# One transfer moved to ScalarE's queue, and bulk loads reordered behind it, in a transformer block on 8 cores

## The chip, the cores and the metric

The kernel runs on the 8 NeuronCores of one Trainium2 chip, in two dies of four. Every core has its own TensorE (PE), VectorE (DVE), ScalarE (ACT), GpSimd (POOL) and SyncE (SP), and 16 DMA engines. The metric is the device time of the slowest core, in microseconds (us), as the median of several runs.

## The reference

The input x is 2 sequences of 2048 tokens with 256 features. Four residual layers follow each other, each on a layer-normalised input; only the first mixes tokens.

```python
x = x + attn_a(layernorm(x))   # 16 heads of 16, causal, spectral-normalised W_qkv and W_proj
x = x + ffn(layernorm(x))      # 8 experts of 256 hidden units, top 2 by softmax, and a shared expert of 512
x = x + attn_b(layernorm(x))   # x * softplus(x W1' + b1) * sum(B * C)
x = x + ffn(layernorm(x))      # the same weights again

# attn_a
att = einsum('bhqd,bhkd->bhqk', q, k) * hd ** -0.5
att = where(causal == 0, big_neg, att)
att = softmax(att, axis=-1)            # exp(att - row maximum) / sum
x   = einsum('bhqk,bhkd->bhqd', att, v)
```

The row maximum of each query, which the softmax subtracts, is what the change is about.

## The kernel before, in words

Four cores share a sequence: core r takes the queries r, r+4, r+8, ... (512 of them) and all 2048 keys up to them. All of the attention is computed in pairs of high and low parts of 32 bit numbers, so queries and keys take 98 rows of a tile: 96 of split features, then two rows that do bookkeeping by the same product. In `kp` (keys) row 96 masks keys that a core must not see, and row 97 is all ones. In `qp` (queries) row 96 is ones, and row 97, `MROW`, is zero until the negated maxima are written into it; from then on the product of `kp` and `qp` is score minus maximum.

*Prologue, to about 88 us.* The inputs are normalised, projected and split. Keys and queries go out to DRAM (`k_split`, `q_split`) and come back in the layout of `kp` and `qp`. The 16 heads form four groups of four (`NG`, `HPG`), each with its slice of `kp` and one of three buffers `qp[g % 3]`. For group 0 the maxima are computed: 40 products (`max_item`, line 954) into three PSUM banks, reduced by DVE (lines 1278 and 1281) into `part`, gathered into `mneg`, transposed by PE (line 945), and copied by ACT into `mneg_t` (`transposed_max`, line 752). SP then issues the transfer of `mneg_t` into row `MROW` of `qp` (`max_rows`, line 500), 8 KB, which signals `s_m[g]`.

*Groups 0 to 3.* `scores` (line 972) starts a group with a wait for `s_m[g]`. A group has 16 steps of 128 keys each. In a step PE makes the scores of four heads, ACT takes the exponential (lines 774 and 769), POOL masks the diagonal (line 638), and two steps later PE multiplies by the values (line 989). Between these a table made at build time (`SLOTS`) places the maxima products of the next group, one to four to a step: those of group 1 begin in the prologue, those of group 2 in step 11 of group 0, and the "turn" of group 1 (transpose, copy, transfer) falls in step 12 of group 0. The other groups follow the same pattern.

*Weights.* `wd` (the gate layer) and ten experts of 768 KB are loaded whole and split into high and low parts by ACT and POOL, one piece to a step (`PREP`, line 692 on ACT, line 580 on POOL): `wd` in steps 2 and 3 of group 0, the six pieces of expert 0 in steps 4 to 9, the first piece of expert 1 in step 10, the others later. ACT waits for the load (`s_wdr`, `s_we[e]`) in front of a piece and takes its instructions in the order written.

*After that* the output projection, and 40 expert units in four passes with the gate layer between them.

*SP's queue* sets the order of all transfers: SP takes its list in the order written, waits included. In front of the change's place it sends keys 1 (three transfers of 512 KB), waits until the split keys and queries are stored, and sends queries 1 (six of 64 KB, line 452).

Of the kernel before, what the change touches and what calls it, by code (L numbers as in the profile page):

```python
# [6 lines left out]
P = 128  # L7
B, N, D = 2, 2048, 256
# [5 lines left out]
CH = 512  # L14
TPC = CH // P
QT = QN // P
KCH = N // CH
KT = N // P
EXP = 8
# [14 lines left out]
HPG = 4  # L34
NG = H // HPG
# [3 lines left out]
MROW = PROW + 1  # L39
ROWS = MROW + 1  # L40
# [25 lines left out]
RING = 3  # L66
# [61 lines left out]
def query_place(h):  # L128

    return h % 2 * (HPG // 2) + h // 2  # L130


def heads(s):
    return slice(s * HPG // 2, (s + 1) * HPG // 2)


def maxes_before(i):
    return sum(b != "turn" for _, b in STREAM[:i])
# [16 lines left out]
HT = QT // 2  # L155
# [22 lines left out]
def build(nc, xk_in, xq_in, krow_in, live_in, wqkv_in, uqkv_in, sqkv_in, wproj_in, uproj_in, sproj_in,  # L178
          wffn_in, wd_in, b13_in, b2_in, gb_in, bd_in, out):
    f32, f32r, bf16 = mybir.dt.float32, mybir.dt.float32r, mybir.dt.bfloat16  # L180
# [9 lines left out]
    with ctx:  # L190
        def sb(name, shape, dt=f32, stack=ctx):
            return stack.enter_context(nc.sbuf_tensor(name, shape, dt))

        def sem(name):
            return ctx.enter_context(nc.semaphore(name))
# [13 lines left out]
        b13 = sb("b13", [P, 2, NE * KC])  # L209
        gb = sb("gb", [P, HT, EXP])  # L210
# [27 lines left out]
        mneg_t = sb("mneg_t", [HPG * QT, P], f32r)  # L238
# [4 lines left out]
        def two(stack, name, raw_shape, dt_raw=f32, dt=f32r):  # L243

            at = ExitStack()
            raw = at.enter_context(nc.sbuf_tensor(f"{name}_raw", raw_shape, dt_raw))
            at.close()
            return raw, stack.enter_context(nc.sbuf_tensor(f"{name}_lo", raw_shape, dt))
# [3 lines left out]
        wd_raw, wd_lo = two(ctx, "wd", [P, KC, GW])  # L252
# [17 lines left out]
        kp = sb("kp", [P, NPAIR, N], f32r, keys)  # L270
# [15 lines left out]
        qp = [sb(f"qp{i}", [P, HPG, QN], f32r, quer) for i in range(RING)]  # L286
# [45 lines left out]
        for e in (7, 8, 0, 1):  # L332
# [24 lines left out]
        s_wk, s_wr, s_u, s_sigma, s_live, s_ffnc, s_bias, s_row, s_krow = (  # L357
            sem(n) for n in ("s_wk", "s_wr", "s_u", "s_sigma", "s_live", "s_ffnc", "s_bias", "s_row", "s_krow"))
# [7 lines left out]
        s_k, s_khi, s_klo, s_vp, s_ve = (sem(n) for n in ("s_k", "s_khi", "s_klo", "s_vp", "s_ve"))  # L366
        s_kst = [sem(f"s_kst{i}") for i in range(KST)]
        s_kl = [sem(f"s_kl{c}") for c in range(KCH)]
        s_kg = [sem(f"s_kg{g}") for g in range(NG)]
        s_ql = [sem(f"s_ql{g}") for g in range(NG)]  # L370
        s_m = [sem(f"s_m{g}") for g in range(NG)]
        s_s1, s_mx, s_pm, s_mt, s_mts = (sem(n) for n in ("s_s1", "s_mx", "s_pm", "s_mt", "s_mts"))
# [5 lines left out]
        s_wdr, s_pwh, s_pwl = sem("s_wdr"), sem("s_pwh"), sem("s_pwl")  # L378
# [33 lines left out]
        def _(sp):  # L412
# [33 lines left out]
            def load_queries(g):  # L446
                sp.wait_ge(s_qzero, 2 * min(g, RING - 1) + 2)
                for s in range(2):
                    for n, part_ in enumerate(Q_PARTS):
                        src = q_s[part_, g * HPG * HD:(g + 1) * HPG * HD, :].rearrange("(r s f) t -> s f r t", s=2, f=HD)[s]  # L450
                        r0 = PAIR * n + HD * s
                        sp.dma_start(qp[g % RING][r0:r0 + HD, heads(s), :].bitcast(f32), src).then_inc(s_ql[g], 16)

            def load_keys(g, cols, done):
                rows, pairs = slice(g * HPG * HD, (g + 1) * HPG * HD), slice(g * HPG // 2, (g + 1) * HPG // 2)
                for n, part_ in enumerate(K_PARTS):
                    src = k_s[part_, rows, cols].rearrange("(r q) t -> q r t", q=PAIR)
                    sp.dma_start(kp[PAIR * n:PAIR * (n + 1), pairs, cols].bitcast(f32), src).then_inc(done, 16)
# [25 lines left out]
            for i in range(NSEQ * KC - KST, NSEQ * KC):  # L484
                stored(i)
            load_queries(1)
            for g in range(2, NG):
                load_keys(g, slice(0, N), s_kg[g])
                if g < RING:
                    load_queries(g)  # L490
            sp.dma_start(b13[:, :, :], b13_in).then_inc(s_ffnc, 16)
            sp.dma_start(gb[:, :, :], gb_in[None, None, :].to_broadcast([P, HT, EXP])).then_inc(s_ffnc, 16)
            sp.dma_start(wd_raw[:, :, :], wd_in).then_inc(s_wdr, 16)

            def load_expert(e):
                sp.dma_start(wraw[e][:, :, :, :].rearrange("p q k n -> p (q k n)"), wffn_in[e]).then_inc(s_we[e], 16)

            def max_rows(g):
                sp.wait_ge(s_mts, g + 1)
                sp.dma_start(qp[g % RING][MROW:ROWS, :, :].rearrange("o h (i q) -> o (h i) q", q=P).bitcast(f32),  # L500
                             mneg_t[:, :].bitcast(f32)).then_inc(s_m[g], 16)

            def sums_out(g):
                sp.wait_ge(s_oc, g + 1)
                if g > 0:
                    sp.wait_ge(s_rg, g * HPG * 16)
                for h in range(HPG):
                    sp.dma_start(dsum[32 * h:32 * h + 32, :], osb[32 * h + HD:32 * h + HD + 1, :].rearrange(
                        "o (s t) -> o s t", s=32)).then_inc(s_dg, 16)

            def sums_back(g):
                sp.wait_ge(s_rd, g + 1)
                if g > 0:
                    sp.wait_ge(s_sh, g)
                for h in range(HPG):
                    sp.dma_start(rden[32 * h:32 * h + 1, :].rearrange("o (s t) -> o s t", s=32),
                                 dsum[32 * h:32 * h + 32, :]).then_inc(s_rg, 16)


            sp.wait_ge(s_tr, NSEQ)  # L520
            load_expert(0)
            max_rows(0)
            sp.wait_ge(s_vp, KCH * 2)
            load_expert(1)
            max_rows(1)
            for g in range(NG - 1):

                sp.wait_ge(s_s2, (g + 1) * KT * 2)
                if g == 0:
                    load_queries(NG - 1)  # L530
                if g < NG - 2:
                    sums_out(g)
                for e in KEYS_FREE[g]:
                    load_expert(e)
                if g < NG - 2:
                    sums_back(g)
                if g + 2 < NG:
                    max_rows(g + 2)

            sp.wait_ge(s_s2, NSTEP * 2)  # L540
            load_expert(6)
# [132 lines left out]
        def _(act):  # L674
# [52 lines left out]
            for n in range(NSEQ):  # L727
                for m in range(KC):
                    act.wait_ge(s_k, n * KC + m + 1)
                    i = n * KC + m  # L730
# [15 lines left out]
            def transposed_max(i):  # L746
                g = STREAM[i][0]
                if g > 0:

                    act.wait_ge(s_m[g - 1], 16)  # L750
                act.wait_ge(s_mt, g + 1)
                act.activation(mneg_t[:, :], ring[i % RING][0:HPG * QT, 0:P], ACT.Copy).then_inc(s_mts, 1)

            def last_high(half):
                cols = slice(half * HALF, (half + 1) * HALF)
                act.wait_ge(s_am, NG + half)
                act.activation(ah[NG - 1][:, cols], rdb[:, cols], ACT.Copy).then_inc(s_ah, 1)

            transposed_max(STREAM.index((0, "turn")))

            act.wait_ge(s_sig, 16)
            for k in range(NSTEP):
# [18 lines left out]
                g, at = k // KT - 1, k % KT  # L781
# [34 lines left out]
            for u in range(NU):  # L816
# [7 lines left out]
                for k in range(KC):  # L824
                    i = act.activation(sil[u % 2][:, k, :], ps2[u % 2][:, 0, k * HALF:(k + 1) * HALF], ACT.Silu,  # L825
                                       bias=b13[:, 0, KC * e + k:KC * e + k + 1])
# [29 lines left out]
        def _(pe):  # L856
# [77 lines left out]
            def max_item(i):  # L934
                g, b = STREAM[i]
                psum = ring[i % RING]
                if i >= RING:

                    if STREAM[i - RING][1] == "turn":
                        pe.wait_ge(s_mts, STREAM[i - RING][0] + 1)  # L940
                    else:
                        pe.wait_ge(s_mx, maxes_before(i - RING) + 1)
                if b == "turn":
                    pe.wait_ge(s_pm, g + 1)
                    pe.transpose(psum[0:HPG * QT, 0:P], mneg[:, :], ident[:, :]).then_inc(s_mt, 1)
                    return
                s, c, h = BANKS[b]
                if b == 0:
                    pe.wait_ge(s_ql[g], 2 * len(Q_PARTS) * 16)
                if g == 0:  # L950
                    pe.wait_ge(s_kl[c], len(K_PARTS) * 16)
                elif b == 0:
                    pe.wait_ge(s_kg[g], len(K_PARTS) * 16)
                pe.matmul(psum[:, :], qp[g % RING][0:ROWS, query_place(h), s * P:(s + 1) * P],  # L954
                          kp[0:ROWS, (HPG * g + h) // 2, c * CH:(c + 1) * CH], start=True, stop=True).then_inc(s_s1, 1)

            def scores(k, r):
                g, j = divmod(k, KT)
# [55 lines left out]
            def max_and_norm(i):  # L1014
                max_item(i)
                if i in SIG_BACK:
                    back_product(SIG_BACK[i])
                if i in SIG_PE:
                    sig_steps[SIG_PE[i]]()
# [604 lines left out]
```

## Time and profile before

| | |
|---|---|
| median of 3 runs (lowest, highest) | 435.92 us (434.48, 436.74) |
| profiled execution: span of the slowest core, core 4 | 432.6 us |
| spans of the 8 cores | 424.0 to 432.6 us |
| busy: PE, DVE, ACT, POOL | 89%, 63%, 50%, 34% |
| chain that ended last: PE, DVE, DMA, issue, ACT | 71%, 10%, 8%, 4%, 4% |
| of these, the transfers qp<-mneg_t | 4% |
| HBM read, written | 20.56 MB, 5.78 MB |

Of the profiled execution the page gives the span, from the first to the last instruction, and no time around it; the runs are timed from outside, so the median lies 3.3 us above the span. The chain is followed back from the last instruction, at each step to what released it. A bracket at a row's end is the idle time of the engine ahead of it, and what ended that. "Us to landing" runs from the issue of a transfer to the arrival of its data.

### The profile page before, as it was taken

The numbers are of one execution on the slowest core, as the hardware profiler recorded it, in microseconds if no ns is written. First come the engines' busy times: TensorE is split into PE (matmuls) and PEld (weight loads), VectorE is DVE, ScalarE is ACT, GpSimd is POOL, SyncE is SP. The second block draws the span as 40 slices with busy tenths as digits, with TensorE's granted clock in tenths as the row PEclk, the third lists the DMA queues.
The fourth block names the chain that finished last, engine by engine and source line by source line (L and its number), as shares of the span: only waits on it lengthen the run. The fifth ranks groups of instructions, "written<-read, shape, count | busy, mean of one in ns | idle before, by whom it ended". The sixth has DMA issues, their size and how long they took to land.

```text
span 432.6 us, 7561 instructions; the slowest of 8 cores (424.0 to 432.6 us)
## 1 busy us (share of the span) xinstructions
PE 384.7 (89%) x2838; PEld 312.5 (72%) x2838; DVE 273.1 (63%) x660; ACT 216.1 (50%) x381; POOL 147.9 (34%) x213
## 2 busy tenths in 40 slices
PE   1583999816999999999998889999999999999996
PEld 1462779405556556555667889999999999999995
DVE  2764677923888898893244887556883759555343
ACT  3563431003776767777774744354545264453331
POOL 3553033400451353363164961014142323323231
PEclk9998899555999999999999989999999999999999
DMA  7757659993001200204008000000000000000000
GB/s 195 181 116 226 139 131 245 188 192 148 1 2 37 75 1 2 77 1 148 2 2 306 1 2 1 2 2 2 0 2 2 0 2 0 2 2 26 2 0 24
DMA packets 13735, 26.87 MB, mean 62 GB/s; under 512 B 3035, under 2 KB 7476, under 8 KB 13108
## 3 DMA queue, kind: packets, MB, share of 16 engines
q1 hardware_dynamic: 13700, 26.40, 23.7%
q8 instruction: 22, 0.36, 0.4%
q14 instruction: 13, 0.11, 0.1%
HBM read 20.56 MB, written 5.78 MB: 61 GB/s over the span
## 4 chain that ended last, share of the span: by engine, by line
PE 71%; DVE 10%; DMA 8%; issue 4%; ACT 4%; SPq 2%; POOL 0%; DVEq 0%; ACTq 0%; POOLq 0%
PE ps L972 10%; PE bank L954 10%; PE ps L859 8%; PE ps L860 8%; PE ps L861 8%; PE bank L989 7%; PE bank L859 5%; PE bank L860 5%; PE bank L861 5%; DMA qp<-mneg_t 4%; DMA key_rows<-krow_in 2%; DMA live<-live_in 2%; PE bank L1136 1%; DVE hf L1521 1%; PE bank L996 1%
## 5 line engine op out<-in xcount | busy, mean ns | idle before, releaser
L859 PE MATMUL ps<-xtf,whi 128*128 128x256 f32 x320 | 91.6, 286 | 0.3 <-DVE hf L1521 0.3
L860 PE MATMUL ps<-xtf,whi 128*128 128x256 f32 x320 | 91.0, 284 | 0.0
L861 PE MATMUL ps<-xtf,w_lo 128*128 128x256 f32 x320 | 90.9, 284 | 0.0
L671 POOL TENSOR_TENSOR hh<-hf,hh 128x512 fp32r<-128x512 f32 x30 | 39.4, 1312 | 118.3 <-ACT hh L835 118.3
L1281 DVE TENSOR_REDUCE part<-bank 128x1 f32<-128x512 f32 x96 | 61.9, 685 | 26.0 <-PE bank L954 25.8
L954 PE MATMUL bank<-kp,qp 98*128 98x512 f32 x160 | 69.4, 469 | 8.7 <-issue 6.9
L972 PE MATMUL ps<-qp,kp 98*128 98x256 f32 (+8 forms) x256 | 63.9, 343 | 14.2 <-DMA qp<-mneg_t 13.6
L774 ACT ACTIVATE pr<-ps,exp_scale 128x1024 f32<-128x1024 f32 (+7 forms) x64 | 55.8, 925 | 33.0 <-PE ps L972 32.8
L972 PEld LDWEIGHTS ps<-qp,kp 98*128 98x128 f32 x256 | 44.2, 196 | 34.1 <-issue 21.6
L859 PEld LDWEIGHTS ps<-xtf,whi 128*128 128x128 f32 x320 | 61.9, 193 | 0.9 <-DVE hf L1521 0.7
L860 PEld LDWEIGHTS ps<-xtf,whi 128*128 128x128 f32 x320 | 61.9, 194 | 0.0
L861 PEld LDWEIGHTS ps<-xtf,w_lo 128*128 128x128 f32 x320 | 61.8, 193 | 0.0
L1521 DVE SCALAR_TENSOR_TENSOR hf<-ps,b,sil 128x256 f32<-128x256 f32 x80 | 34.9, 478 | 39.2 <-PE ps L861 26.2
L835 ACT ACTIVATE hh<-hf 128x512 fp32r<-128x512 f32 x40 | 25.3, 632 | 65.9 <-DVE hf L1521 65.9
L954 PEld LDWEIGHTS bank<-kp,qp 98*128 98x128 f32 x160 | 32.3, 209 | 29.4 <-DVE part L1281 10.8
L638 POOL TENSOR_SCALAR_AFFINE_SELECT pr<-pr 128x128 f32<-128x128 f32 x64 | 20.8, 325 | 92.3 <-ACT pr L774 72.5
L1278 DVE CUSTOM_DVE_ANT_0 bank<-bank,mask_max 128x512 f32<-128x512 f32 x64 | 43.1, 711 | 9.2 <-PE bank L954 8.8
L1440 DVE SCALAR_TENSOR_TENSOR x<-bank,gate,x 128x256 f32<-128x256 f32 x80 | 34.9, 477 | 20.9 <-PE bank L861 20.8
L580 POOL TENSOR_TENSOR w_lo<-w_raw,whi 128x256 fp32r<-128x256 f32 x60 | 44.5, 758 | 10.3 <-ACT whi L692 10.1
L859 PE MATMUL bank<-whi,hh 128*128 128x256 f32 x160 | 47.0, 294 | 0.4 <-DVE x L1440 0.4
L825 ACT ACTIVATE sil<-ps,b 128x256 f32<-128x256 f32 x80 | 33.3, 467 | 26.4 <-PE ps L861 26.2
L860 PE MATMUL bank<-w_lo,hh 128*128 128x256 f32 x160 | 45.5, 285 | 0.0
(201 smaller groups left out, 649.0 us busy)
## 6 DMA issues: line engine op xcount, KB each, us to landing
w_raw<-wffn_in SPq DMA_DIRECT2D x10, 768.0 KB, 5.9
kp<-k_split SPq DMA_DIRECT2D x9, 512.0 KB, 14.0
k_split<-kst SPq DMA_DIRECT2D x8, 512.0 KB, 5.9
xs<-xk_in SPq DMA_DIRECT2D x4, 512.0 KB, 8.8
kp<-k_split SPq DMA_DIRECT2D x12, 128.0 KB, 3.6
qp<-q_split SPq DMA_DIRECT2D x24, 64.0 KB, 4.6
q_split<-kst SPq DMA_DIRECT2D x2, 512.0 KB, 5.2
wq<-wqkv_in SPq DMA_DIRECT2D x3, 256.0 KB, 7.3
```

The costliest lines, as they stand in the source:

```text
L580: pool.tensor_tensor(piece_of(wlo, wd_lo, piece), piece_of(wraw, wd_raw, piece), piece_of(whi, wd_hi, piece).bitcast(f32), ALU.subtract).t ...
L671: pool.tensor_tensor(hh[u % HRING][1][:, :, :], hf[u % 2][:, :, :], hh[u % HRING][0][:, :, :].bitcast(f32), ALU.subtract).then_inc(s_hlo, 1)
L774: act.activation(pr[k % PRING][:, 2 * r:2 * r + 2, w0:CH], ps2[r][:, :, w0:CH], ACT.Exp, scale=exp_scale[:, 0:1]).then_inc(s_ex2, 1)
L859: pe.matmul(out_ap, lh, rh, start=start, stop=False)
L860: pe.matmul(out_ap, lh, rl, start=False, stop=False)
L861: return pe.matmul(out_ap, ll, rh, start=False, stop=stop)
L954: pe.matmul(psum[:, :], qp[g % RING][0:ROWS, query_place(h), s * P:(s + 1) * P], kp[0:ROWS, (HPG * g + h) // 2, c * CH:(c + 1) * CH], star ...
L972: mm = pe.matmul(to, kp[0:ROWS, HPG // 2 * g + r, j * P:(j + 1) * P], qp[g % RING][0:ROWS, query_place(2 * r + s), c0:CH], start=True, sto ...
L1278: dve.tensor_tensor_reduce(out=ring[i % RING][:, :], in0=ring[i % RING][:, :], in1=mask_max[:, :], scale=1.0, scalar=-3e38, op0=ALU.add, o ...
L1281: dve.tensor_reduce(part[g % 2][:, h, s, c:c + 1], ring[i % RING][:, :], AX.X, ALU.max).then_inc(s_mx, 1)
L1440: i = dve.scalar_tensor_tensor(xs_, py[u % 2][:, t * D:(t + 1) * D], gate[ph % 2][:, t, e:e + 1], xs_, ALU.mult, ALU.add)
L1521: i = dve.scalar_tensor_tensor(hf[u % 2][:, k, :], ps2[u % 2][:, 1, k * HALF:(k + 1) * HALF], b13[:, 1, KC * e + k:KC * e + k + 1], sil[u ...
```

## The change

ACT now issues the transfer of `mneg_t` itself, right behind the copy, in `transposed_max`; `max_rows` and its four calls on SP are gone. SP waits for the first of these transfers to land (`s_m[0]`), and then sends what stood ahead of it: `wd`, expert 0, keys 2, queries 2, keys 3, expert 1, and the small `b13` and `gb`. The maxima products read 97 rows of `qp` and `kp`, without `MROW`.

```diff
@@ SP
             load_queries(1)
-            for g in range(2, NG):
-                load_keys(g, slice(0, N), s_kg[g])
-                if g < RING:
-                    load_queries(g)
-            sp.dma_start(b13[:, :, :], b13_in).then_inc(s_ffnc, 16)
-            sp.dma_start(gb[:, :, :], gb_in[None, None, :].to_broadcast([P, HT, EXP])).then_inc(s_ffnc, 16)
-            sp.dma_start(wd_raw[:, :, :], wd_in).then_inc(s_wdr, 16)
...
-            def max_rows(g):
-                sp.wait_ge(s_mts, g + 1)
-                sp.dma_start(qp[g % RING][MROW:ROWS, :, :].rearrange("o h (i q) -> o (h i) q", q=P).bitcast(f32),
-                             mneg_t[:, :].bitcast(f32)).then_inc(s_m[g], 16)
...
+            sp.wait_ge(s_m[0], 16)
             sp.wait_ge(s_tr, NSEQ)
+            sp.wait_ge(s_vp, KCH * 2)
+            sp.dma_start(wd_raw[:, :, :], wd_in).then_inc(s_wdr, 16)
             load_expert(0)
-            max_rows(0)
-            sp.wait_ge(s_vp, KCH * 2)
+            for g in range(2, NG):
+                load_keys(g, slice(0, N), s_kg[g])
+                if g < RING:
+                    load_queries(g)
             load_expert(1)
-            max_rows(1)
+            sp.dma_start(b13[:, :, :], b13_in).then_inc(s_ffnc, 16)
+            sp.dma_start(gb[:, :, :], gb_in[None, None, :].to_broadcast([P, HT, EXP])).then_inc(s_ffnc, 16)
             for g in range(NG - 1):
...
                 if g < NG - 2:
                     sums_back(g)
-                if g + 2 < NG:
-                    max_rows(g + 2)
@@ ACT
                 act.activation(mneg_t[:, :], ring[i % RING][0:HPG * QT, 0:P], ACT.Copy).then_inc(s_mts, 1)
+                act.wait_ge(s_mts, g + 1)
+                act.dma_start(qp[g % RING][MROW:ROWS, :, :].rearrange("o h (i q) -> o (h i) q", q=P).bitcast(f32),
+                              mneg_t[:, :].bitcast(f32)).then_inc(s_m[g], 16)
@@ PE
-                pe.matmul(psum[:, :], qp[g % RING][0:ROWS, query_place(h), s * P:(s + 1) * P],
-                          kp[0:ROWS, (HPG * g + h) // 2, c * CH:(c + 1) * CH], start=True, stop=True).then_inc(s_s1, 1)
+                pe.matmul(psum[:, :], qp[g % RING][0:MROW, query_place(h), s * P:(s + 1) * P],
+                          kp[0:MROW, (HPG * g + h) // 2, c * CH:(c + 1) * CH], start=True, stop=True).then_inc(s_s1, 1)
```

On SP, from the loads of group 1 on to the end of group 0 (`w0_raw` is expert 0's tile, `qp0` the query buffer of group 0; - is before, + the change; line numbers are each kernel's own):

```order
 L458 DMA kp<-k_split 32x2x2048 x3
 L452 DMA qp1<-q_split 16x2x512 x6
+L511 DMA wd_raw<-wd_in 128x592
+L489 DMA w0_raw<-wffn_in 128x1536
 L458 DMA kp<-k_split 32x2x2048 x3
 L452 DMA qp2<-q_split 16x2x512 x6
 L458 DMA kp<-k_split 32x2x2048 x3
-L491 DMA b13<-b13_in 128x40
-L492 DMA gb<-gb_in 128x2x8
-L493 DMA wd_raw<-wd_in 128x592
-L496 DMA w0_raw<-wffn_in 128x1536
-L500 DMA qp0<-mneg_t 1x16x128
```

The keys and queries of groups 2 and 3, `wd` and expert 0 stood ahead of the first `mneg_t` transfer. That transfer has left SP, the wait for it stands between `qp1` and `wd_raw`, and `wd` and expert 0 now come in front of the keys.

On ACT, steps 9 to 13 of group 0, before:

```order
L692 ACTIVATE whi0<-w0_raw 128x256
L769 ACTIVATE pr1<-ps2_0,exp_scale 128x4x192
L692 ACTIVATE whi1<-w1_raw 128x256
L769 ACTIVATE pr2<-ps2_1,exp_scale 128x4x160
L769 ACTIVATE pr0<-ps2_0,exp_scale 128x4x128
L752 ACTIVATE mneg_t<-bank5 16x128
L769 ACTIVATE pr1<-ps2_1,exp_scale 128x4x96
```

and now:

```order
L684 ACTIVATE whi0<-w0_raw 128x256
L764 ACTIVATE pr1<-ps2_0,exp_scale 128x4x192
L684 ACTIVATE whi1<-w1_raw 128x256
L764 ACTIVATE pr2<-ps2_1,exp_scale 128x4x160
L764 ACTIVATE pr0<-ps2_0,exp_scale 128x4x128
L744 ACTIVATE mneg_t<-bank5 16x128
L746 DMA qp1<-mneg_t 1x16x128
L764 ACTIVATE pr1<-ps2_1,exp_scale 128x4x96
```

The transfer for group 1 stands between the copy and the exponential of step 13 (`pr1<-ps2_1`, 128x4x96); the first piece of expert 1 (`whi1`) keeps its place behind the exponential of step 10.

## Rows read from the trace of the kernel before

**Rows 1.** the chain that ended last: start, length (us), what
```profile
84.85 16.36 DMA qp<-mneg_t
```

**Rows 2.** tile mneg_t: min/median/max ns, and its transfers to landing
```profile
L752 ACT ACTIVATE mneg_t<-bank x4: 250/258/266, 84.6 to 193.4; 16x128 fp32r<-16x128 f32 x4
...
DMA to landing us min/median/max: 1.8/1.8/16.4
```

**Rows 3.** SP's queue, 60 to 132 us: start, length (us), line, transfer, count
```profile
70.66 2.68 SPq L452 DMA_DIRECT2D qp<-q_split  x6
...
80.86 0.34 SPq L496 DMA_DIRECT2D w_raw<-wffn_in  x1
84.85 0.56 SPq L500 DMA_DIRECT2D qp<-mneg_t  x1
85.46 0.57 SPq L496 DMA_DIRECT2D w_raw<-wffn_in  x1
131.44 0.51 SPq L500 DMA_DIRECT2D qp<-mneg_t  x1
```

**Rows 4.** PE timeline: start, length, line, shape, count, [idle before <-releaser]
```profile
84.73 3.02 PE L954 MATMUL bank<-kp,qp 98*128 98x512 f32 x5 [0.20 <-DVE part L1278]
101.35 1.19 PE L972 MATMUL ps<-qp,kp 98*128 98x512 f32 x2 [13.60 <-DMA qp<-mneg_t]
...
107.78 0.65 PE L972 MATMUL ps<-qp,kp 98*128 98x448 f32 x2
...
129.82 0.40 PE L954 MATMUL bank<-kp,qp 98*128 98x512 f32 x1
...
135.19 0.73 PE L972 MATMUL ps<-qp,kp 98*128 98x512 f32 x2
...
139.60 0.57 PE L972 MATMUL ps<-qp,kp 98*128 98x448 f32 x2
```

**Rows 5.** issues at 70.6–73.4, 85.4–86.2, and all: count, size, us to landing
```profile
qp<-q_split SPq DMA_DIRECT2D x6, 64.0 KB, 6.5
...
w_raw<-wffn_in SPq DMA_DIRECT2D x1, 768.0 KB, 17.5
...
w_raw<-wffn_in SPq DMA_DIRECT2D x10, 768.0 KB, 5.9
```

**Rows 6.** section 2 of the page: GB/s in 40 slices of 10.8 us
```profile
GB/s 195 181 116 226 139 131 245 188 192 148 1 2 37 75 1 2 77 1 148 2 2 306 1 2 1 2 2 2 0 2 2 0 2 0 2 2 26 2 0 24
```

**Rows 7.** ACT's timeline, 100 to 140 us
```profile
110.26 0.45 ACT L692 ACTIVATE wd_hi<-wd_raw 128x296 fp32r<-128x296 f32 x1
...
115.60 0.42 ACT L692 ACTIVATE whi<-w_raw 128x256 fp32r<-128x256 f32 x1
...
128.02 0.41 ACT L692 ACTIVATE whi<-w_raw 128x256 fp32r<-128x256 f32 x1
...
131.16 0.25 ACT L752 ACTIVATE mneg_t<-bank 16x128 fp32r<-16x128 f32 x1
132.04 0.58 ACT L769 ACTIVATE pr<-ps,exp_scale 128x384 f32<-128x384 f32 x1 [0.63 <-PE ps L972]
```

**Rows 8.** stretches: busy us (count) of PE, PEld, DVE, ACT, POOL; PEclk; DMA; GB/s
```profile
72.00:74.00 2.00, 2.00 (x17) 1.89 (x15) 1.66 (x5) 0.00 (x0) 0.00 (x0) 0.95 0.98 200
...
78.00:80.00 2.00, 2.00 (x5) 1.01 (x5) 1.88 (x5) 0.00 (x0) 0.00 (x0) 0.50 1.12 189
...
106.00:108.00 2.00, 2.00 (x6) 1.59 (x6) 1.27 (x3) 1.84 (x2) 0.00 (x0) 0.51 0.00 0
108.00:110.00 2.00, 2.00 (x14) 0.96 (x13) 2.00 (x4) 1.76 (x3) 0.31 (x1) 1.00 0.00 0
```

**Rows 9.** the cores, and what core 7 waited for at line 972
```profile
core 4: 432.6 us, clock 0.944
...
core 7: 429.1 us, clock 0.946
...
  DMA qp<-mneg_t: 14.1, 1
```

## The prediction

> **What bounds the kernel now.** I read the chain of waits first. By the page, TensorE carries 71% of it, so what TensorE waits for is what counts. One link stands out: the transfer of mneg_t into qp, 16.36 us long, from 84.85 us [rows 1]. Then the transfers of that tile: four of them, three land in about 1.8 us, one takes 16.4 [rows 2]. Then SP's queue, to see why: the slow one is the first, for head group 0, issued at 84.85 behind expert 0's weights (80.86) and the loads ahead of those; the second, at 131.44, has nothing ahead of it [rows 3]. Its data are not late: ScalarE's copy starts at 84.6 and takes 0.26 [rows 2], and SP issues at once. Then TensorE's timeline: its last prologue product ends at 84.73 + 3.02 = 87.75, and the first scores start at 101.35, after 13.60 us idle whose releaser is this transfer [rows 4]. So the bound here is the order of transfers in one queue: 8 KB wait behind megabytes that nobody needs yet.
>
> From 101.35 on TensorE is the limit. In group 0 ScalarE waits for line 972's scores between its exponentials, 0.63 us ahead of step 13 for example [rows 7].
>
> **The change, part by part.**
>
> *First transfer.* The loads that stood ahead now come after it. What is left ahead on SP are the keys and queries of group 1. Queries 1 are issued from 70.66 to 73.34; the middle one starts about 71.9 and lands 6.5 us later, at 78.4 [rows 3, 5]. So nothing is in flight when ScalarE issues at about 84.9. I take the landing of the three undisturbed transfers, 1.8 us: 86.7. That is before TensorE ends its prologue at 87.75, so the whole wait of 13.60 us goes and the scores start at 87.75. The issue from ScalarE's queue is not in the trace; below, it could cost nothing more than SP's 0.56 us; above, a first transfer on that queue could take as long as an expert load, 5.9 us [rows 5], and land at 90.8, which would leave 10.5 of the 13.6. I take 1.8, since the same bytes go to the same place. **Term: -13.6.**
>
> *Issue on ScalarE, four times.* Each costs ScalarE the issue, 0.51 to 0.56 us on SP [rows 3], and a wait for its own 0.25 us copy. The first falls while ScalarE has nothing to do. For group 1 the copy ends at 131.41, and the next exponential starts at 132.04 after an idle 0.63 us [rows 7]: the issue fits. If that cover were gone, TensorE would wait for step 13's exponential, at most 0.56 each, 1.7 for three. A gain below zero is out: SP issued promptly as well. **Term: 0, bound +1.7.**
>
> *Loads behind the transfer.* SP now waits for the first transfer to land (86.7), then issues wd, expert 0, keys 2, queries 2, keys 3, expert 1, b13 and gb. Who needs them, counted from the start of the scores and shifted by 13.6: wd at 110.26, now 96.7; expert 0 at 115.60, now 102.0; keys and queries 2 with the first maxima product of group 2 at 129.82, now 116.2; expert 1 at 128.02, now 114.4, the earliest piece that is far back in the queue [rows 4, 7].
>  - wd and expert 0 are first. An expert takes 5.9 us [rows 5], so even the second should be down by about 86.7 + 0.8 (two issues) + 5.9 + 2 for wd's 296 KB = 95.4: 6.6 us early.
>  - The six large loads are, by the shapes in SP's list, 296 + 768 + 1536 + 384 + 1536 + 768 KB = 5.41 MB. Before, the same set (with the two tiny ones) went from queries 1's landing at 78.4 to expert 1's at 85.46 + 17.5 = 103.0, 24.6 us or 220 GB/s [rows 3, 5]. With 1.8 us ahead for the first landing: 86.7 + 1.8 + 24.6 = 113.1 for expert 1, 1.3 us ahead of need. Keys and queries 2 are 3.0 of the 5.4 MB: 86.7 + 1.8 + 13.6 = 102.1, 14 us ahead.
>  - At the page's slower slices, 188 GB/s [rows 6], expert 1 lands at 86.7 + 1.8 + 28.8 = 117.3, 2.9 us late. ScalarE would stall in front of step 11's exponential, and TensorE a step later. I take the measured 24.6 for the same set, so no stall. **Term: 0, bound +2.9.**
>
> *Transfers for groups 1 to 3.* They were issued at once and landed in 1.8 us (131.44 to 133.24), 1.95 us before group 1's scores at 135.19 [rows 2 to 4]. The loads are over by the shifted 117.8. SP loses three waits, and what stood behind them (sums, experts 2 to 5) waits for later events of its own. **Term: 0.**
>
> *97 rows instead of 98 in the maxima products.* A product streams 512 columns either way. **Term: 0.**
>
> *Clock.* [...] The first two steps took 107.78 - 101.35 = 6.43 us, against 139.60 - 135.19 = 4.41 for those of group 1 at the full clock [rows 4], although group 1's carry more products: at least 2.0 us, and half of 6.6, 3.3, at most. The clock had fallen already at about 73.9, in front of the wait, and stayed low while TensorE was shown busy (2.00 of 2.00 us at 78 to 80) [rows 8]. So I let the same slow start come at 87.75. **Term: 0, bound -3.3.**
>
> Sum: -13.6, with ends at -16.9 and -5.9 (3.1, 1.7 and 2.9 given back). The profiled execution's span is 432.6 us; it becomes 419.0. Is core 4 still the slowest? Core 7, the next, loses a wait of 14.1 from 429.1 [rows 9], 415.0, so yes; and where another core ends last the gain is about its own wait. The runs' median of 435.92 lies 3.3 above the span: 419.0 + 3.3 = **422.3**.
>
> **Rivals.**
> 1. *The clock rises sooner.* The gap of 13.6 us disappears, and TensorE goes from the prologue's products straight into the scores. [...] It gives 2.0 to 3.3 more: 419.0 to 420.3. Chance 0.13.
> 2. *Expert 1's weights become the wait.* The margin is 1.3 us; rival 1 would eat it. At 188 GB/s, 2.9 late: 425.2. If the loads took half as long again as before (36.9 us, an estimate of mine from the 24.6), expert 1 lands at 125.4, 11 late: 433.3. For it: all cores load at once, now beside their own compute. Against: they did so before as well, at 220 GB/s. Chance 0.11, of which 0.02 end within half a percent of no change.
> 3. *Slower: the clock stays low through group 0.* Without a break between prologue and scores, TensorE, which was granted half clock for 14 us of the prologue though shown busy, goes on at half. Place: the 27.4 us from 107.78 to 135.19. Price: between the 46% by which the two slow steps exceeded the two fast ones (6.43 / 4.41), 12.6 us, and a full doubling, 27.4. It decides against the change where it costs over 13.6, that is where all of group 0 stays low and TensorE has no slack: up to 435.9 - 13.6 + 27.4 = 449.7. Against: with the same products the clock came back 6.6 us into the group. Chance 0.03.
>
> That the first transfer would still be late (something else in front of it) has 0.01: nothing else is issued in the 10 us before.
>
> **How the numbers follow.** The forecast, 422.3, has 0.72, between 420.5 and 424.5 with ScalarE's issue and the runs' own scatter. Half a percent, 2.2 us, is about what a measurement of this kernel can tell from no change. Faster by more than that: 0.72 + 0.13 + 0.09 + 0.01 = 0.95; within: 0.02; slower: 0.03. The range of 418.5 to 428.0 takes in rival 1 whole, and rival 2 up to some 6 us of stall; it leaves out rival 2's tail and rival 3, under 1 in 10. The sum's upper end, 435.9 - 5.9 = 430.0, needs three unlikely bounds at once; any two of them, at most 6.0, reach 428.3.
>
> **What would show it.** In the changed profile: the first mneg_t transfer issued by ScalarE near 84.9 and landing within about 2 us; TensorE's wait for it gone, the first scores at about 87.8; wd, expert 0 and the keys issued from 86.7 on, and transfers busy until about 113; ScalarE's conversion of expert 1 near 114 without a wait for a transfer; group 0's step time and the low clock's 6.6 us as before; everything after it shifted by 13.6. Wrong would be a wait of ScalarE for w_raw or wd_raw, a wait of TensorE for kp or qp in group 0, idle TensorE ahead of step 13, or a clock that stays at half past 100 us.

## The result, and the profile after

The changed kernel takes 422.4 us, the median of 4 runs (420.52 to 423.67); the kernel before beside it takes 436.33. The ratio is 0.9695, with a 95% interval of 0.9659 to 0.9732. The forecast was 422.3. In a later set of runs the changed kernel took 421.1, ratio 0.9676 (0.9614 to 0.9739). A few executions here and below fell in a slower state (in one of 463.04 us of the kernel before, the cores of one die show a granted clock of 0.81 to 0.86, those of the other 0.95): they stand in the medians, and the ratios leave them out (without one of 467.89 us the kernel before takes 435.92 us, and the gain is 13.5). The profiled execution took 422.28 us with a span of 420.6, so only 1.7 lie around the span, not 3.3.

The slowest core is now core 1. Tile `mneg_t` on that core (the changed kernel's lines are 5 to 8 lower than before's), which answers to [rows 2]:

```profile
L744 ACT ACTIVATE mneg_t<-bank x4: 252/260/267, 87.5 to 182.5; 16x128 fp32r<-16x128 f32 x4
L746 ACTq DMA_DIRECT2D qp<-mneg_t x4: 510/518/605, 87.8 to 182.8; - x4
...
who waited for it (us, times):
  ACT ah L779: 0.6, 1
...
DMA to landing us min/median/max: 1.8/1.8/1.8
```

All four transfers land in 1.8 us. TensorE is no longer among those who wait for this tile. SP's queue, with start, length, line, transfer and count:

```profile
72.83 2.62 SPq L452 DMA_DIRECT2D qp<-q_split  x6
89.70 0.36 SPq L511 DMA_DIRECT2D wd_raw<-wd_in  x1
90.10 0.43 SPq L489 DMA_DIRECT2D w_raw<-wffn_in  x1
90.57 1.51 SPq L458 DMA_DIRECT2D kp<-k_split  x3
92.13 2.85 SPq L452 DMA_DIRECT2D qp<-q_split  x6
95.02 1.36 SPq L458 DMA_DIRECT2D kp<-k_split  x3
96.83 0.35 SPq L489 DMA_DIRECT2D w_raw<-wffn_in  x1
```

Against [rows 3], 14 us pass between queries 1 and the next issue, and `wd` goes out at 89.70, when the maxima rows (issued by ACT at 87.84) have landed. TensorE's timeline of the same stretch, which answers to [rows 4]:

```profile
87.71 3.02 PE L949 MATMUL bank<-kp,qp 97*128 97x512 f32 x5 [0.20 <-DVE part L1273]
90.52 1.06 PE L967 MATMUL ps<-qp,kp 98*128 98x512 f32 x2
...
96.42 0.58 PE L967 MATMUL ps<-qp,kp 98*128 98x448 f32 x2
...
124.16 0.72 PE L967 MATMUL ps<-qp,kp 98*128 98x512 f32 x2
```

The five products of 3.02 us are the same, and the scores follow with no idle bracket, where 13.60 us stood. Group 1 starts 33.64 us after group 0; before, it was 33.84. ScalarE's timeline, the rows that answer to [rows 7]:

```profile
98.90 0.46 ACT L684 ACTIVATE wd_hi<-wd_raw 128x296 fp32r<-128x296 f32 x1
...
104.48 0.42 ACT L684 ACTIVATE whi<-w_raw 128x256 fp32r<-128x256 f32 x1
...
116.98 0.41 ACT L684 ACTIVATE whi<-w_raw 128x256 fp32r<-128x256 f32 x1
...
120.12 0.25 ACT L744 ACTIVATE mneg_t<-bank 16x128 fp32r<-16x128 f32 x1
120.40 0.51 ACTq L746 DMA_DIRECT2D qp<-mneg_t  x1
121.04 0.58 ACT L764 ACTIVATE pr<-ps,exp_scale 128x384 f32<-128x384 f32 x1 [0.66 <-PE ps L967]
```

No bracket names a weight load on this core. The issue for group 1 ends at 120.91, and the exponential of step 13 still waits for scores, with 0.66 us idle credited to line 967 (0.63 before): the issue is hidden. The stretches around the clock's rise, in the columns of [rows 8]:

```profile
88.00:90.00 2.00, 2.00 (x5) 0.86 (x4) 1.76 (x6) 0.00 (x0) 0.31 (x1) 0.50 0.02 4
...
94.00:96.00 2.00, 2.00 (x7) 1.65 (x6) 1.81 (x4) 1.03 (x2) 0.32 (x1) 0.51 1.03 300
96.00:98.00 2.00, 1.96 (x9) 1.21 (x7) 1.70 (x4) 1.88 (x3) 0.31 (x1) 1.00 1.08 217
```

The granted clock is still half (0.50) when the scores start, and full (1.00) from 96, 5.5 us into the group (6.6 before).

The same three distances on all eight cores, taken from each core's timelines and span (range over the cores):

| us | before | after |
|---|---|---|
| copy of group 0's maxima (ACT) to first scores (PE) | 11.4 to 17.3 | 2.98 to 2.99 |
| first scores to those of group 1 | 33.0 to 33.8 | 32.9 to 33.7 |
| from there to the end of the span | 296.0 to 297.5 | 296.0 to 297.8 |

Only the first line moves by more than its own scatter. On core 4, the slowest before, it goes from 16.79 to 2.98, by 13.8 us, and the span of that core from 432.6 to 418.9, by 13.7. Averaged over the cores the line falls by 11.3 us (from 14.3) and the span by 10.3. The metric gains more than the average, because it counts the slowest core, and that one had nearly the longest wait. Now the distance is the same on every core, and the slowest is the one whose copy comes last, core 1 at 87.54 (core 4 before: 84.56).

### The profile page after: what moved, and what is told of

The parts are those of the page before. It is cut to its first block, busy times and chain, and to the rows that moved or that the text cites. A ratio compares the mean times of both kernels' runs of the same rounds, so it can differ in the third digit from the quotient of the medians.

```text
span 420.6 us, 7562 instructions; the slowest of 8 cores (414.1 to 420.6 us)
## 1 busy us (share of the span) xinstructions
PE 386.0 (92%) x2838; PEld 315.4 (75%) x2838; DVE 274.5 (65%) x660; ACT 215.5 (51%) x381; POOL 148.3 (35%) x213
## 4 chain that ended last, share of the span: by engine, by line
PE 72%; DVE 13%; DMA 6%; ACT 5%; issue 3%; SPq 1%; POOL 0%; DVEq 0%; ACTq 0%
PE bank L949 11%; PE ps L967 10%; PE ps L854 8%; PE ps L855 8%; PE ps L856 8%; PE bank L984 7%; PE bank L854 5%; PE bank L855 5%; PE bank L856 5%; DMA k_split<-kst 2%; ACT pr L769 2%; DMA xs<-xk_in 2%; DMA q_split<-kst 1%; DVE stats L1185 1%; DVE bank L1273 1%
## 5 line engine op out<-in xcount | busy, mean ns | idle before, releaser
L949 PE MATMUL bank<-kp,qp 97*128 97x512 f32 x160 | 69.6, 470 | 8.9 <-DMA qp<-q_split 7.2
L769 ACT ACTIVATE pr<-ps,exp_scale 128x1024 f32<-128x1024 f32 (+7 forms) x64 | 55.7, 924 | 17.7 <-PE ps L967 17.3
L967 PE MATMUL ps<-qp,kp 98*128 98x256 f32 (+8 forms) x256 | 63.0, 339 | 0.7 <-ACT pr L769 0.5
L949 PEld LDWEIGHTS bank<-kp,qp 97*128 97x128 f32 x160 | 32.4, 210 | 29.8 <-DVE part L1276 10.8
L820 ACT ACTIVATE sil<-ps,b 128x256 f32<-128x256 f32 x80 | 33.3, 467 | 26.4 <-PE ps L856 26.2
```

Source lines behind the costliest of these rows:

```text
L769: act.activation(pr[k % PRING][:, 2 * r:2 * r + 2, w0:CH], ps2[r][:, :, w0:CH], ACT.Exp, scale=exp_scale[:, 0:1]).then_inc(s_ex2, 1)
L949: pe.matmul(psum[:, :], qp[g % RING][0:MROW, query_place(h), s * P:(s + 1) * P], kp[0:MROW, (HPG * g + h) // 2, c * CH:(c + 1) * CH], star ...
L967: mm = pe.matmul(to, kp[0:ROWS, HPG // 2 * g + r, j * P:(j + 1) * P], qp[g % RING][0:ROWS, query_place(2 * r + s), c0:CH], start=True, sto ...
```

## The experiments

Times are medians; each set had the kernel before beside it (435.1, 435.6 and 435.8 us in the three sets).

**1. Which half makes the gain.** The change has two halves: another issuing queue, and another order. `queue_alone` moves only the issue to ScalarE; `order_alone` leaves it on SP, and puts it ahead of the loads.

`queue_alone`, against the kernel before (all calls of `max_rows` go from SP, ScalarE's `transposed_max` gets the two lines of the change, and TensorE reads 97 rows as there):

```diff
-            max_rows(0)
...
+                act.wait_ge(s_mts, g + 1)
+                act.dma_start(qp[g % RING][MROW:ROWS, ...], mneg_t).then_inc(s_m[g], 16)
```

`order_alone`, against the kernel before, in SP's queue (the lists in brackets stand for the loads in their order; the maxima products keep their 98 rows, and SP does not wait for the landing):

```diff
-            (keys 2, queries 2, keys 3, b13, gb, wd, expert 0)
             max_rows(0)
-            (expert 1)
+            (wd, expert 0, keys 2, queries 2, keys 3, expert 1, b13, gb)
             max_rows(1)
```

> The first half of the change alone: ScalarE issues the maxima rows on its own queue, but all loads stay ahead of it on SP as before (expert 1 too is now in flight before it). Theory (order of the transfers makes the gain, the issuing queue none): the 8 KB still land behind the loads, some 14 to 18 us after the issue, TensorE waits about 13 us, and the time is that of before, 434 to 438 us. Rival (the second queue is served in turn with the first): the 8 KB land 2 to 5 us after the issue, TensorE waits 0 to 2.5 us, and the time is within 2.5 us of the changed kernel, 422 to 425 us.

Measured: 428.94 us (428.37 to 431.32), ratio 0.9851 (0.9792 to 0.991): 6 us, somewhat under half of the gain. Neither side had that. Tile `mneg_t`, and a row each of SP's queue and of TensorE's timeline, on its slowest core:

```profile
L745 ACTq DMA_DIRECT2D qp<-mneg_t x4: 511/518/597, 87.5 to 189.7; - x4
...
DMA to landing us min/median/max: 1.8/1.8/9.8
```

```profile
81.50 1.42 SPq L496 DMA_DIRECT2D w_raw<-wffn_in  x2
```

```profile
97.46 1.19 PE L966 MATMUL ps<-qp,kp 98*128 98x512 f32 x2 [7.08 <-DMA qp<-mneg_t]
```

Issued at 87.49, 6 us behind two experts, the 8 KB land at 97.3, before `wd` (issued 80.58, landed 20.5 later, at 101.1) and before the experts (22.6 to landing; expert 1 too is now ahead of it), and about with keys 3 (78.7 plus 18.8). So on this core it overtakes the transfers issued last, not those issued earlier. On all eight cores it took 8.9 to 9.8 us and TensorE waited 6.2 to 7.1. Over the cores the landing fell from between 10.9 and 16.8 us before to between 8.9 and 9.8, with the loads still ahead: the 8 KB were carried between the loads, and the other queue saved more than the time of an issue (0.51 to 0.60 us). Why it is 9 us on every core was not settled.

> The second half alone: SP issues the first maxima rows itself, ahead of the loads, which follow in the changed order without a wait for the landing; the later maxima rows stay on SP. Theory (order makes the gain): the first transfer lands in 1.8 to 2.5 us, no wait of TensorE for it, time 421 to 424 us, as the changed kernel. Rival (SP's queue is needed free, or ScalarE's own issue is what helps): TensorE still waits over 5 us, time over 427 us.

Measured: 420.59 us (419.89 to 421.87), ratio 0.9659 (0.9595 to 0.9723); all four transfers land in 1.7 to 1.9 us, and no core's TensorE waits for one. On the slowest core, a row of tile `mneg_t`, two of SP's queue, and the first scores, which follow with no idle bracket:

```profile
DMA to landing us min/median/max: 1.7/1.8/1.8
```

```profile
85.56 0.56 SPq L493 DMA_DIRECT2D qp<-mneg_t  x1
86.22 0.51 SPq L516 DMA_DIRECT2D wd_raw<-wd_in  x1
```

```profile
88.26 1.05 PE L972 MATMUL ps<-qp,kp 98*128 98x512 f32 x2
```

The order alone gives the whole gain. ScalarE's own queue adds nothing that can be measured, and neither does SP's wait for the landing: `wd` goes out 0.66 us behind the 8 KB here, before they have landed.

**2. 97 rows or 98.**

`rows98`, against the change:

```diff
-                pe.matmul(psum[:, :], qp[g % RING][0:MROW, ...], kp[0:MROW, ...])
+                pe.matmul(psum[:, :], qp[g % RING][0:ROWS, ...], kp[0:ROWS, ...])
```

> The changed kernel with 98 instead of 97 rows in the maxima products, as before. Theory (a product costs its columns, not its rows): 470 ns a product as with 97 rows, time the same as the changed kernel within 1 us (421.5 to 423.5 us). Rival (a row more costs something): 160 products, each over 5 ns longer, time up by 0.8 us or more.

Measured: 422.16 us (419.32 to 423.74). The product costs the same, 470 ns; the groups by line, with 98 rows:

```profile
L949 PE MATMUL bank<-kp,qp 98*128 98x512 f32 x160 | 69.5, 470 | 9.1 <-issue 7.4 <-DVE part L1273 0.9 <-DVE part L1276 0.6
```

and in the changed kernel, with 97:

```profile
L949 PE MATMUL bank<-kp,qp 97*128 97x512 f32 x160 | 69.6, 470 | 8.9 <-DMA qp<-q_split 7.2 <-DVE part L1273 0.9 <-DVE part L1276 0.6
```

With its columns the cost does change: the scores' products, all of 98 rows, take 473 ns with 512 columns and 304 with 256 (means in the changed kernel).

**3. What a late expert 1 costs.** The forecast had left 1.3 us between the load and its use.

`e1_late`, against the change:

```diff
+            sp.wait_ge(s_s2, 2 * 11)
             load_expert(1)
```

> The changed kernel with expert 1's load held on SP until the scores of step 10 of group 0 are made, so that it lands some 5.6 us after them, about 4.8 us after ScalarE wants its first piece. Theory (ScalarE takes its list in order, so its stall reaches TensorE a step later): TensorE idle 4 to 5 us in steps 11 to 13, time up by 3.5 to 5 us, 426 to 427.5 us. Rival (slack between ScalarE and TensorE hides it): under 1.5 us more, below 424 us.

Measured: 431.26 us (429.69 to 432.55), 9 us more than the change, although the stall is of the size that was set. On the slowest core, ScalarE's timeline, then TensorE's, then stretches of 2 us:

```profile
118.73 0.42 ACT L685 ACTIVATE whi<-w_raw 128x256 fp32r<-128x256 f32 x1 [4.44 <-DMA w_raw<-wffn_in]
```

```profile
119.88 0.50 PE L968 MATMUL ps<-qp,kp 98*128 98x256 f32 x2 [2.69 <-ACT pr L765]
```

```profile
118.00:120.00 2.00, 0.12 (x1) 0.12 (x2) 0.00 (x0) 1.27 (x3) 0.78 (x2) 1.00 0.08 9
120.00:122.00 2.00, 2.00 (x14) 1.24 (x15) 0.76 (x2) 1.12 (x3) 0.66 (x3) 0.61 0.02 4
122.00:124.00 2.00, 2.00 (x14) 1.38 (x13) 0.87 (x2) 0.47 (x1) 0.17 (x1) 0.50 0.00 0
136.00:138.00 2.00, 2.00 (x11) 0.54 (x9) 1.35 (x3) 1.85 (x3) 0.28 (x1) 0.62 0.08 11
138.00:140.00 2.00, 2.00 (x12) 1.43 (x8) 1.27 (x5) 0.60 (x1) 0.76 (x2) 1.00 0.28 38
```

ScalarE stalls 4.44 us and TensorE 2.69. Then TensorE's clock falls to half (0.50) at about 120.5 and stays there to about 137.5, through the end of group 0 and the start of group 1, although TensorE is at work again. It does so on all eight cores of this execution, for 17.1 to 20.5 us. TensorE's idle time after the stall is 1.40 to 2.69 us over the cores, where 4 to 5 were expected, and ScalarE's longest stall in group 0 is 3.2 to 4.4. Averaged over the cores, group 0 takes 38.0 us, 4.5 more than in the changed kernel, and the stretch from group 1 to the end 302.3, 5.7 more. So of some 10 us only 1.4 to 2.7 are TensorE's idle time; most of the rest goes with the half clock. The fall is not certain: in four of the other seven executions one core has a span of 415 to 418 us at a mean clock of 0.962 to 0.966, as in the changed kernel.

**4. Expert 1 first.** `e1_first`, against the change, moves its load ahead of the keys; `again` is the changed kernel once more beside it.

```diff
             load_expert(0)
+            load_expert(1)
             for g in range(2, NG):
...
-            load_expert(1)
```

> The changed kernel with expert 1's load directly behind expert 0's, ahead of the keys of groups 2 and 3. Theory (expert 1 lands just about when ScalarE wants it, and waits of 0.7 to 1.2 us on some cores are the whole of what is left there): ScalarE's waits for expert weights vanish on all cores, keys 2 still land over 8 us ahead of need, time 0 to 1 us less than the changed kernel run beside it. Rival (the keys of group 2 become late and TensorE waits for kp): more than 1 us slower.

> The changed kernel once more, as a yardstick for the other runs of this set: 421 to 424 us, ratio to before 0.966 to 0.973.

Measured: 421.3 us (420.81 to 423.35) for e1_first, ratio 0.9692 (0.9648 to 0.9736), against 421.1, ratio 0.9676, for the changed kernel beside it: no difference that can be measured. Group 0 takes 33.4 to 33.7 us on e1_first's cores, the changed kernel's 32.9 to 33.7. No core of e1_first waits for expert 1 in group 0, where cores 2, 4 and 6 of the changed kernel waited 1.2, 0.8 and 0.7 us; TensorE's timelines of those three show no idle bracket in that group, so these waits were hidden. Not every wait of ScalarE for weights went: six cores of e1_first still wait 0.2 to 0.9 us at 163 to 167 us for expert 3, which is loaded after group 1 (0.2 to 0.7 on three cores of the changed kernel).

**5. More work for TensorE ahead of the scores.** Rival 1 of the prediction said that the clock might rise sooner. It did not by itself, so two kernels give TensorE more to do: the last 14 (or 28) maxima products of the prologue are made twice into the same bank. `warm_tail`, against the change, in TensorE's `max_item` (`warm_more` has 21 in place of 35):

```diff
+                again = 2 if 35 <= i < PROLOGUE else 1
...
-                pe.matmul(psum[:, :], ...).then_inc(s_s1, 1)
+                for _ in range(again):
+                    mm = pe.matmul(psum[:, :], ...)
+                mm.then_inc(s_s1, 1)
```

> The changed kernel with the last 14 maxima products of the prologue (the last 9 of them and those before them from the 36th on) made twice into the same bank, so that TensorE works more while VectorE sets the pace. Theory (the half clock at the start of group 0 costs 2.0 to 3.3 us and comes from how little TensorE does at the end of the prologue): the clock rises before or at the start of the scores, the first two steps take 4.4 to 5 us in place of 6.4, time 1.5 to 3 us less than the changed kernel. Rival (the clock follows something else, or the doubled products hold the prologue up): clock as before, time 0 to 3 us more.

> As warm_tail, with the last 28 maxima products of the prologue made twice, which begins before the clock falls. Theory: the clock does not fall in the prologue or comes back well before the scores; the prologue's small products too run at the full clock; time 2 to 5 us less than the changed kernel. Rival: the added 14 products at 0.2 to 0.43 us each lie on TensorE's path in the prologue, up to 6 us more.

Measured: 428.1 us (421.59 to 430.39) and 431.19 us (429.32 to 437.86). warm_more is slower than the changed kernel beside it (421.1). warm_tail is not so in every execution: two of six took 421.59 and 422.47 us, four took 427.24 to 430.39. In each of those four, one to three cores, of either die, have spans of 425 to 429 us, and the others at most 420.3. But the clock did rise sooner, as the theory had it. warm_tail's slowest core, stretches of 2 us, then its ScalarE:

```profile
84.00:86.00 2.00, 1.76 (x7) 1.03 (x5) 1.83 (x10) 0.00 (x0) 0.69 (x3) 0.88 0.02 4
86.00:88.00 2.00, 1.40 (x5) 0.68 (x5) 2.00 (x9) 0.27 (x1) 2.00 (x1) 1.00 0.00 0
...
122.00:124.00 2.00, 2.00 (x15) 1.18 (x14) 1.39 (x2) 0.47 (x1) 0.58 (x2) 0.51 0.00 1
138.00:140.00 2.00, 2.00 (x8) 1.73 (x8) 1.33 (x5) 0.39 (x1) 0.00 (x0) 0.73 0.51 124
```

```profile
118.83 0.42 ACT L684 ACTIVATE whi<-w_raw 128x256 fp32r<-128x256 f32 x1 [3.82 <-DMA w_raw<-wffn_in]
```

The clock is back at 84.5, before the scores at 90.33, and the first two steps take 3.95 us (90.33 to 94.28) in place of 5.90. Now expert 1 is wanted sooner than it lands: ScalarE waits 3.82 us, and the clock falls from 122 to 139, as in experiment 3. The span of this core is 428.3, 8.5 over the next. TensorE was idle for 2.06 us there. On cores 2 and 6 ScalarE waited 2.87 and 3.05 us, and TensorE 1.12 and 1.30; they kept their clock, and have spans of 416.2 and 418.5. That is rival 1 eating the margin of rival 2. warm_more shows the same: ScalarE waited 2.6 to 3.5 us on four cores, and the clock fell for 17 us on two of them, core 5 (TensorE idle for 1.79 us) and core 7 (1.34), not on cores 1 (0.85) and 3 (1.29). Besides, its copies start 2.8 us later than the changed kernel's on average (86.5 against 83.7), so the added products do lie on the prologue's path.

**6. Both together.** warm_e1 joins warm_tail and e1_first. warm_split also sends `wd` and expert 0 straight behind queries 1, ahead of the wait for `s_m[0]`.

> The doubled last 14 maxima products of the prologue together with expert 1's load directly behind expert 0's. Theory (the clock comes back before the scores with the doubled products and saves about 2 us in the first two steps; what ate that was expert 1's load, then due earlier, whose stall let the clock fall for 17 us on some cores): no wait of ScalarE over 0.5 us for expert weights, no fall of the clock in groups 0 and 1 on any core, time 1 to 3 us less than the changed kernel: 418.5 to 421 us. Rival (the fall at 118 to 139 us came from the doubled products themselves, or from load in general): it is there again, and the time is above 424 us.

> As warm_e1, and wd and expert 0 are loaded straight behind queries 1, into the pause in which no transfer runs (about 78 to 87 us), only the rest waits for the first maxima rows. Theory (these 1.06 MB are down before ScalarE issues the maxima rows, so the first transfer still lands in 1.8 to 3 us, and everything behind comes 5 us earlier; nothing waits for it any more): time as warm_e1 within 1 us. Rival (the loads overlap the maxima rows on a core or two and hold them up, as they did by 9 us with the queue alone): TensorE waits over 2 us for them somewhere, time over 422 us.

Measured: 421.38 us (ratio 0.9669, 0.9611 to 0.9728) and 421.57 us (419.73 to 422.56; ratio 0.9678, 0.9634 to 0.9722). The falls of 17 us are gone on all cores, and group 0 takes 31.7 to 31.8 us on every core of both, 1.8 us less than the changed kernel's mean of 33.5. The time is no better. Mean over the eight cores, from the timelines and spans:

| us | after | warm_e1 | warm_split |
|---|---|---|---|
| start of the maxima's copy | 83.7 | 84.7 | 84.6 |
| group 0 | 33.5 | 31.7 | 31.7 |
| group 1 to the end | 296.6 | 297.4 | 297.4 |

About 1 us is given back in the prologue, where the 14 doubled products lie (ScalarE waits 15.5 us for the transposed maxima in warm_tail against 14.7 in the change), and though this mean itself moves, it is 82.6 to 84.0 in the eight profiles without the doubling and 84.6 to 84.9 in the three with 14 doubled products. 0.8 us is given back later: on six of warm_e1's cores the clock falls once more for 3.4 to 6.8 us between 186 and 221 us, and there the last stretch takes 297.1 to 298.5; on the other two it takes 296.2. The changed kernel has such a fall on four cores (296.4 to 297.8, against 296.0 to 296.1). What brings it was not settled. ScalarE also waits for expert 3 in group 2, which misses what both kernels were expected to show: 1.2 to 1.7 us on all eight cores of warm_e1, and 1.0 to 2.6 on those of warm_split. The load is issued as long before its use as in the changed kernel, but takes 5.4 to 7.1 us to land in place of 4.5 to 5.1. That this wait brings the fall is not shown: in the changed kernel the three cores that wait (0, 4 and 6) have no fall and the four that fall (1, 2, 3 and 7) do not wait; in its second run the five cores that wait are the five that fall; and in warm_e1 all wait and two do not fall. An earlier load of expert 3 was not tried. warm_split's first transfer takes 2.3 to 3.7 us to land in place of 1.8, but TensorE's products cover that: the distance from copy to scores is 2.99 to 3.01 us on all cores.

## Why the prediction was right, and where it was off

- **First transfer, -13.6.** Right. The wait is gone on all cores; copy to scores is 2.98 us. The unknown price of an issue on ScalarE's queue is 1.8 us to landing, as taken, not the 5.9 of the upper end.
- **Issue on ScalarE, 0.** Right: 0.51 to 0.60 us each, and step 13's exponential waits for scores as long as before.
- **Loads behind the transfer, 0.** The sum was right, the step was not exact. Expert 1 landed at 96.83 + 18.8 = 115.6 on core 1, 26.0 us after the first transfer's landing, where 26.4 was forecast, and 1.4 us ahead of use, where 1.3 was forecast. But the working took one core for all: on cores 2, 4 and 6 ScalarE waited 1.2, 0.8 and 0.7 us in front of expert 1's first piece, which the prediction had named as a sign of being wrong. TensorE's slack hid it (experiment 4).
- **97 rows, 0; transfers of groups 1 to 3, 0.** Right (experiment 2, and 1.8 us for all four).
- **Clock, 0.** Nearly: 5.5 us at half after the start instead of 6.6 (before, 0.51 until 108, with the first scores at 101.35 [rows 4, 8]), and 5.90 us for two steps instead of 6.43. The bound of 3.3, half of that 6.6, was the author's estimate; no run shows it. What a sooner clock gave group 0 was 1.8 us (experiment 6).
- **From span to time.** Off twice. The text took core 4 to stay the slowest, at 419.0; core 4 came out at 418.9, but core 1 at 420.6, since its prologue was later in this execution (its copy at 87.54, against core 4's 84.56 before). And the 3.3 us set a median over runs against the span of one execution: in executions that have both numbers, the time lies 1.7 to 2.7 us above the span of the slowest core, for the kernel before as for the changed one. So the profiled execution before was one of the shorter ones. The two errors, 1.6 up and 1.6 down, cancel; that the forecast lies 0.1 us from the measured time is luck, and the mechanism does not rest on it.
- **Rival 1** did not happen by itself; its chance, 0.13, was the author's estimate. Made to happen, it gave 1.8 us in group 0, just under the 2.0 to 3.3 of the text, and none of it was left in the time (experiment 6).
- **Rival 2** was priced too low: the text charged a stall with its own length. 4.4 us of it cost 9, and with it the clock fell to half for 17.1 us (experiment 3).
- **Rival 3** did not happen. A clock that stays low through TensorE's work does occur (0.50 for 17.1 to 20.5 us, experiment 3), but after a stall inside group 0.

## What to carry to other kernels

A small transfer that the next stage waits for belongs ahead of the bulk loads in its queue (here 8 KB took 1.8 us to landing ahead of them, and 10.9 to 16.8 behind them), and whether it does is seen from one number: its time to landing against that of its undisturbed siblings. Moving it to a second queue helped only in part here while the bulk was in flight (8.9 to 9.8 us to landing, 6 us of the 14). When loads are pushed back, work out for each when it is wanted, on the slowest and on the fastest core, and price a miss with the clock that TensorE loses afterwards, not with the stall alone (here 4.44 us of stall cost 9, with 17.1 to 20.5 us at half clock).

## What the runs showed of the hardware

- Issued on ScalarE's queue (`queue_alone`) with megabytes in flight from SP's, 8 KB landed in 8.9 to 9.8 us on all eight cores, on the slowest core before loads that SP had issued 5.6 to 6.9 us sooner. In SP's queue behind the loads (before) they took 10.9 to 16.8 us, and ahead of them (the change, `order_alone`) 1.7 to 1.9.
- After TensorE had been idle for 1.34 to 2.69 us late in group 0, its granted clock went to half (0.50) for 17.1 to 20.5 us, with matmuls running all the while: on 8 of 8 cores (experiment 3), on one core of warm_tail (2.06 us) and on two of warm_more (1.79 and 1.34). After 0.38 to 1.30 us on six other cores of these two kernels it did not (experiment 5). Elsewhere it went otherwise: after 1.43 us in front of warm_more's first scores (core 7) the clock fell for 3.4 us only.
- Near the end of the prologue, from 68 to 76 us on, the clock went to half and stayed there for 27.3 to 34.1 us in the kernel before, 17.1 to 20.5 in the changed kernel, whose scores come sooner, and 10.2 on all eight cores of warm_tail, where TensorE was given more products. So in these runs it came back sooner where TensorE was given its work sooner or more of it; what brings it back beyond that was not shown.
